# A fused interaction network and MLP: new plans for the order of tiles and side work, an earlier half of x, and constant products in a wait

### What is the reference?

```
e  = stack of 32 table lookups                      # 512 x 32 x 16  (x0)
xk = x0
for W in (W0, W1, W2):                              # W0: 32x32x64; W1, W2: 32x64x64
    xk = relu(einsum('bmd,bhd,mhk->bkd', x0, xk, W))
    outs.append(sum(xk, axis=2))
z = concatenate(outs, axis=1)                       # 512 x 192
h = relu(concatenate([z, dense_ctx]) @ W_top1 + b_top1)
h = relu(h @ W_top2 + b_top2)
y = h @ W_top3
```

### Which lines change?

All four plans get other places and other tiles for GpSimd: in chunk 0 it makes 10 tiles instead of 7, in chunk 1 10 instead of 14, in chunk 2 13 instead of 14, in chunk 3 18 instead of 17. At the start VectorE makes its half of the first x (half_x) ahead of its last four copies into x0b, which become steps ahead of tile 0 of phase (1, 0); ScalarE evicts its half ahead of its first two copies. The spreads on TensorE that feed these copies move with them. TensorE runs products of constants (keep_warm) at two places of chunk 0: one ahead of tile 2 of phase (1, 1), and 14 ahead of tile 0 of phase (2, 1). The first tile of a phase may now be GpSimd's.

```diff
+    def first_by_vector(self, ph):
+        return min(t for t in range(NT) if not self.by_pool(ph, t))
...
-             pool_tiles={(1, 0): (), (2, 0): (), (1, 1): (3, 5, 8, 10, 13), (2, 1): (7, 13)},
-             gathers={(1, 1): (0, 0, 0, 0, 0), (2, 1): (8, 7)},
-             l0_pair1=[((2, 0), 5), ((2, 0), 6), ((2, 0), 7), ((2, 0), 9), ((2, 0), 11), ((2, 0), 13)],
-             x0=((1, 1), 1), split=[((1, 1), 3), ((1, 1), 6)], turn=((1, 1), 9),
-             l0_pair0=[((2, 1), 0), ((2, 1), 0), ((2, 1), 0), ((2, 1), 3), ((2, 1), 5), ((2, 1), 7)],
-             sums={((2, 0), 0): (0, 0), ((2, 0), 8): (1, 0), ((1, 1), 2): (0, 1), ((1, 1), 4): (2, 0), ((2, 1), 6): (1, 1)})
-SPREAD_LATER = [(i, ((1, 0), i // 2 - 2)) for i in range(6, 2 * (NT - SPREAD_V))]
-PAIR1_X0, PAIR1_SPLIT, PAIR1_TURN = ((1, 0), 4), [((1, 0), 8), ((1, 0), 15), ((2, 0), 1)], ((2, 0), 3)
+            pool_tiles={(1, 0): (), (2, 0): (3, 6, 11, 14), (1, 1): (0, 7, 9, 10, 13), (2, 1): (5,)},
+            gathers={(1, 1): (0, 0, 0, 0, 0), (2, 1): (7,), (2, 0): (0, 0, 0, 0)},
+            l0_pair1=[((2, 0), 1), ((2, 0), 2), ((2, 0), 3), ((2, 0), 5), ((2, 0), 6), ((2, 0), 8)],
+            x0=((1, 1), 0), split=[((1, 1), 10), ((1, 1), 12)], turn=((1, 1), 12),
+            l0_pair0=[((2, 1), 1), ((2, 1), 1), ((2, 1), 5), ((2, 1), 5), ((2, 1), 8), ((2, 1), 10)],
+            sums={((2, 0), 0): (0, 0), ((2, 0), 2): (1, 0), ((1, 1), 10): (0, 1), ((1, 1), 6): (2, 0), ((2, 1), 4): (1, 1)})
+SPREAD_V_LATER = [(8, ((1, 0), 0)), (9, ((1, 0), 0)), (10, ((1, 0), 0)), (11, ((1, 0), 0))]
+FILL = [(((1, 1), 2), 0, 1), (((2, 1), 0), 0, 14)]
+SPREAD_LATER = [(6, ((1, 0), 0)), (7, ((1, 0), 0)), (8, ((1, 0), 1)), (9, ((1, 0), 1)), (10, ((1, 0), 2)), (11, ((1, 0), 2)), (12, ((1, 0), 3)), (13, ((1, 0), 3)), (14, ((1, 0), 3)), (15, ((1, 0), 5)), (16, ((1, 0), 6)), (17, ((1, 0), 7)), (18, ((1, 0), 7)), (19, ((1, 0), 9))]
+PAIR1_X0 = ((1, 0), 2)
+PAIR1_SPLIT = [((1, 0), 6), ((1, 0), 15), ((2, 0), 1)]
+PAIR1_TURN = ((2, 0), 0)
 SECOND = Plan(FIRST, phases=[(1, 0), (1, 1), (2, 0), (2, 1)],
-              pool_tiles={(1, 0): (10, 13), (1, 1): (4, 7, 10, 11), (2, 0): (0, 2, 6, 9, 11, 13), (2, 1): (7, 13)},
-              gathers={(1, 0): (11, 5), (1, 1): (1, 0, 0, 0), (2, 0): (0, 0, 0, 0, 0, 0), (2, 1): (8, 7)},
...
+            pool_tiles={(1, 0): (6,), (1, 1): (2, 4, 5, 8), (2, 0): (0, 1, 8, 13), (2, 1): (9,)},
+            gathers={(1, 0): (16,), (1, 1): (9, 0, 0, 0), (2, 0): (0, 1, 6, 0), (2, 1): (8,)},
...
 THIRD = Plan(SECOND, phases=[(1, 0), (1, 1), (2, 0), (2, 1)],
-              pool_tiles={(1, 0): (10, 13), (1, 1): (4, 7, 10, 11), (2, 0): (0, 2, 6, 9, 11, 13), (2, 1): (7, 13)},
-              gathers={(1, 0): (11, 5), (1, 1): (1, 0, 0, 0), (2, 0): (0, 0, 0, 0, 0, 0), (2, 1): (0, 0)},
...
+            pool_tiles={(1, 0): (6, 9), (1, 1): (2, 4, 8, 10, 13, 14), (2, 0): (8, 13), (2, 1): (4, 10, 14)},
+            gathers={(1, 0): (10, 7), (1, 1): (0, 0, 0, 0, 0, 0), (2, 0): (0, 0), (2, 1): (0, 0, 0)},
...
 LAST = Plan(THIRD, phases=[(1, 0), (1, 1), (2, 0), (2, 1)],
-            pool_tiles={(1, 0): (4, 7, 12), (1, 1): (2, 5, 8, 11), (2, 0): (2, 3, 8, 11, 12), (2, 1): (3, 6, 10, 13, 14)},
+            pool_tiles={(1, 0): (6, 11), (1, 1): (0, 5, 6, 10, 13), (2, 0): (1, 4, 7, 11, 14), (2, 1): (1, 3, 6, 9, 12, 14)},
...
-SUM_BEFORE = ((1, 0), 4)
+SUM_BEFORE = ((1, 0), 11)
...
             squares(0, 0)
-            for i in range(2):
-                copy_first(i)
             evict_x(0, 0, 0)
             act.sem_inc(acts_out[0], 1)
-            for i in range(2, 2 * (NT - SPREAD_V)):
+            for i in range(2 * (NT - SPREAD_V)):
...
+            def copy_first(i):
+                t, half, dst, src = first_tile(i, False)
+                dve.wait_ge(x0b_spread_v, i + 1)
+                dve.tensor_copy(dst, src).then_inc(x0b_in[0][t // TG], 12)
...
+                    hooks += [(at, lambda i=i: copy_first(i)) for i, at in SPREAD_V_LATER]
...
-            for i in range(2 * SPREAD_V):
-                t, half, dst, src = first_tile(i, False)
-                dve.wait_ge(x0b_spread_v, i + 1)
-                dve.tensor_copy(dst, src).then_inc(x0b_in[0][t // TG], 12)
+            for i in range(2 * SPREAD_V - len(SPREAD_V_LATER)):
+                copy_first(i)
             dve.wait_ge(z_a_free, RING_A + NT0)
             half_x(0, 0)
...
+            def keep_warm(bank, n):
+
+                if bank == 0:
+                    pe.wait_ge(acts_out[0], 3)
+                else:
+                    pe.wait_ge(x0_copied, 2)
+                for _ in range(n):
+                    pe.matmul(acc[:, bank, :], ident, spread_sb[:, 0:GRP // P, :].rearrange("p t k -> p (t k)"),
+                              start=True, stop=True)
...
+                    hooks += [(at, lambda i=i: spread_first(i, False)) for i, at in SPREAD_V_LATER]
                     hooks += [(at, lambda i=i: spread_first(i, True)) for i, at in SPREAD_LATER]
+                    hooks += [(at, lambda bank=bank, n=n: keep_warm(bank, n)) for at, bank, n in FILL]
```

More of the change, by code:

```diff
@@ L84 @@
-             sums={((2, 0), 0): (0, 0), ((2, 0), 8): (1, 0), ((1, 1), 2): (0, 1), ((1, 1), 4): (2, 0), ((2, 1), 6): (1, 1)})
-SPREAD_LATER = [(i, ((1, 0), i // 2 - 2)) for i in range(6, 2 * (NT - SPREAD_V))]
-PAIR1_X0, PAIR1_SPLIT, PAIR1_TURN = ((1, 0), 4), [((1, 0), 8), ((1, 0), 15), ((2, 0), 1)], ((2, 0), 3)
-SECOND = Plan(FIRST, phases=[(1, 0), (1, 1), (2, 0), (2, 1)],
-              pool_tiles={(1, 0): (10, 13), (1, 1): (4, 7, 10, 11), (2, 0): (0, 2, 6, 9, 11, 13), (2, 1): (7, 13)},
-              gathers={(1, 0): (11, 5), (1, 1): (1, 0, 0, 0), (2, 0): (0, 0, 0, 0, 0, 0), (2, 1): (8, 7)},
[L90 to L93, removed]
@@ L94 @@
-THIRD = Plan(SECOND, phases=[(1, 0), (1, 1), (2, 0), (2, 1)],
-              pool_tiles={(1, 0): (10, 13), (1, 1): (4, 7, 10, 11), (2, 0): (0, 2, 6, 9, 11, 13), (2, 1): (7, 13)},
-              gathers={(1, 0): (11, 5), (1, 1): (1, 0, 0, 0), (2, 0): (0, 0, 0, 0, 0, 0), (2, 1): (0, 0)},
[L97 to L100, removed]
+            pool_tiles={(1, 0): (), (2, 0): (3, 6, 11, 14), (1, 1): (0, 7, 9, 10, 13), (2, 1): (5,)},
@@ new lines @@
+FILL = [(((1, 1), 2), 0, 1), (((2, 1), 0), 0, 14)]
[3 more added lines that the diff above has]
+PAIR1_TURN = ((2, 0), 0)
+SECOND = Plan(FIRST, phases=[(1, 0), (1, 1), (2, 0), (2, 1)],
+            pool_tiles={(1, 0): (6,), (1, 1): (2, 4, 5, 8), (2, 0): (0, 1, 8, 13), (2, 1): (9,)},
+            gathers={(1, 0): (16,), (1, 1): (9, 0, 0, 0), (2, 0): (0, 1, 6, 0), (2, 1): (8,)},
+            l0_pair1=[((1, 0), 1), ((1, 0), 5), ((1, 0), 6), ((1, 0), 8), ((1, 0), 9), ((1, 0), 10)],
+            x0=((1, 1), 1), split=[((1, 1), 9), ((1, 1), 11)], turn=((2, 1), 1),
+            l0_pair0=[((2, 1), 4), ((2, 1), 5), ((2, 1), 6), ((2, 1), 6), ((2, 1), 9), ((2, 1), 9)],
+            sums={((1, 0), 10): (0, 0), ((1, 1), 5): (0, 1), ((1, 1), 9): (1, 0), ((2, 1), 8): (1, 1), ((2, 1), 14): (2, 0)})
@@ new lines @@
+THIRD = Plan(SECOND, phases=[(1, 0), (1, 1), (2, 0), (2, 1)],
+            pool_tiles={(1, 0): (6, 9), (1, 1): (2, 4, 8, 10, 13, 14), (2, 0): (8, 13), (2, 1): (4, 10, 14)},
+            gathers={(1, 0): (10, 7), (1, 1): (0, 0, 0, 0, 0, 0), (2, 0): (0, 0), (2, 1): (0, 0, 0)},
+            l0_pair1=[((1, 0), 0), ((1, 0), 3), ((1, 0), 7), ((1, 0), 8), ((1, 0), 8), ((1, 0), 9)],
+            x0=((1, 1), 3), split=[((2, 0), 3), ((2, 0), 9)], turn=((2, 0), 8),
+            l0_pair0=[((2, 1), 1), ((2, 1), 3), ((2, 1), 4), ((2, 1), 9), ((2, 1), 9), ((2, 1), 10)],
+            sums={((1, 0), 10): (0, 0), ((1, 1), 12): (0, 1), ((1, 1), 11): (1, 0), ((2, 1), 13): (1, 1), ((2, 1), 10): (2, 0)})
@@ L101 @@
 LAST = Plan(THIRD, phases=[(1, 0), (1, 1), (2, 0), (2, 1)],
-            pool_tiles={(1, 0): (4, 7, 12), (1, 1): (2, 5, 8, 11), (2, 0): (2, 3, 8, 11, 12), (2, 1): (3, 6, 10, 13, 14)},
+            pool_tiles={(1, 0): (6, 11), (1, 1): (0, 5, 6, 10, 13), (2, 0): (1, 4, 7, 11, 14), (2, 1): (1, 3, 6, 9, 12, 14)},
             gathers={},
-            l0_pair1=[((1, 0), 1), ((1, 0), 3), ((1, 0), 4), ((1, 0), 5), ((1, 0), 9), ((1, 0), 10)],
-            x0=None, split=[], turn=None, l0_pair0=[],
-            sums={((1, 0), 6): (0, 0), ((1, 1), 3): (0, 1), ((1, 1), 8): (1, 0), ((2, 0), 15): (1, 1), ((2, 1), 11): (2, 0)})
+            l0_pair1=[((1, 0), 0), ((1, 0), 2), ((1, 0), 4), ((1, 0), 5), ((1, 0), 7), ((1, 0), 7)],
@@ L107 @@
+            x0=None, split=[], turn=None,
+            l0_pair0=[],
+            sums={((1, 0), 10): (0, 0), ((1, 1), 8): (0, 1), ((1, 1), 12): (1, 0), ((2, 1), 11): (1, 1), ((2, 1), 14): (2, 0)})
 PLANS = [FIRST, SECOND, THIRD, LAST]
-SUM_BEFORE = ((1, 0), 4)
+SUM_BEFORE = ((1, 0), 11)
 AN = 2 * NT0
@@ L651, in chunk @@
                         k = count.vector[ph, t]
-                        if t == 0 and first and (layer - 1, p) in SHARED[1:]:
+                        begins = t == count.first_by_vector(ph)
```

(7 more changed lines are left out.)

### What did one profiled run look like?

How to read it: one execution, slowest core, us unless ns; L and a number is a source line. 1 busy time by engine, 2 the same in 40 slices (tenths; PEclk the granted TensorE clock), 3 DMA queues, 4 the chain that set the end, 5 groups by cost and what they waited for, 6 DMA issues and landing times.

```text
span 400.3 us, 4249 instructions
## 1 busy us (share of the span) xinstructions
PE 336.9 (84%) x1476; PEld 103.9 (26%) x1476; DVE 315.7 (79%) x285; ACT 157.3 (39%) x236; POOL 249.9 (62%) x184
## 2 busy tenths in 40 slices
PE   0035978699769599999899989698999999899997
PEld 0031212122213133232232323232323232222242
DVE  3621697998585689989999779699997997999910
ACT  0125346524622626365434453463433628041022
POOL 3877777760258887876877788868740424857700
PEclk9999989979989699999999999899999999999999
DMA  9501004997079999970199999921999999202000
GB/s 167 75 6 20 7 9 121 286 269 197 0 228 288 247 273 260 255 183 29 76 284 278 275 253 262 237 67 35 276 254 262 258 269 269 62 0 80 0 0 0
DMA packets 23965, 64.24 MB, mean 160 GB/s; under 512 B 12644, under 2 KB 16488, under 8 KB 16712
## 3 DMA queue, kind: packets, MB, share of 16 engines
q1 hardware_dynamic: 11784, 59.63, 56.0%
q10 hardware_dynamic: 8064, 3.29, 4.2%
q0 software_dynamic: 4096, 1.06, 2.4%
HBM read 62.90 MB, written 1.05 MB: 160 GB/s over the span
## 4 chain that ended last, share of the span: by engine, by line
PE 57%; DVE 15%; POOL 11%; issue 9%; ACT 4%; DMA 1%; ACTq 1%; SPq 0%; DVEq 0%; POOLq 0%
PE acc L752 45%; DVE z_v L663 10%; POOL z_g L329 4%; POOL rows L305 4%; PE x_ps L718 3%; POOL z_g L322 2%; DVE features L600 2%; PE q_ps L861 2%; ACT x_pool L412 2%; PE q_ps L718 2%; PE q_ps L746 1%; DVE rows L580 1%; PE x_ps L848 1%; DMA z_g<-base_first 1%; PE q_ps L697 1%
## 5 line engine op out<-in xcount | busy, mean ns | idle before, releaser
L663 DVE TENSOR_TENSOR z_v<-x_ps,x0b 128x1024 f32<-128x1024 f32 x204 | 235.8, 1213 | 24.4 <-PE acc L752 16.3
L752 PE MATMUL acc<-z_v,w_sb 128*64 128x512 f32 x836 | 207.7, 614 | 17.1 <-DVE z_v L663 9.7
L322 POOL TENSOR_TENSOR z_g<-x_pool,x0b 128x1024 f32<-128x1024 f32 x52 | 125.9, 2434 | 86.6 <-PE acc L752 35.7
L305 POOL DMA_INDIRECT rows<-table,ids_all x96 | 91.1, 949 | 27.8 <-issue 26.4
L752 PEld LDWEIGHTS acc<-z_v,w_sb 128*64 128x64 f32 x836 | 56.6, 140 | 143.2 <-issue 89.0
L752 PE MATMUL acc<-z_g,w_sb 128*64 128x512 f32 x208 | 55.4, 615 | 5.5 <-POOL z_g L322 5.4
L412 ACT ACTIVATE x_ps<-acc 64x512 f32<-64x512 f32 x58 | 33.1, 570 | 58.5 <-PE acc L752 58.0
L329 POOL DMA_INDIRECT z_g<-table,ids_first x32 | 32.7, 1021 | 14.8 <-issue 9.4
L752 PE MATMUL acc<-z_a,w_sb 128*64 128x512 f32 x140 | 38.5, 634 | 0.0
L412 ACT ACTIVATE x_pool<-acc 64x512 f32<-64x512 f32 x60 | 35.5, 592 | 1.5 <-DVE x_ps L630 0.6
L408 ACT ACTIVATE z_a<-x_ps 128x1024 f32<-128x1024 f32 x21 | 21.5, 1026 | 36.0 <-PE acc L752 31.6
(11 more groups left out here) (67 smaller groups left out, 123.7 us busy)
## 6 DMA issues: line engine op xcount, KB each, us to landing
x0b<-x_dram SPq DMA_DIRECT2D x56, 512.0 KB, 15.5
x0b<-x_dram SPq DMA_DIRECT2D x112, 256.0 KB, 16.9
rows<-table,ids_all POOLq DMA_INDIRECT x96, 7.8
w_sb<-w ACTq DMA_DIRECT2D x8, 128.0 KB, 5.3
x_dram<-x_t ACTq DMA_DIRECT2D x6, 128.0 KB, 1.9
z_g<-table,ids_first POOLq DMA_INDIRECT x32, 2.3
x0b<-w_top SPq DMA_DIRECT2D x1, 512.0 KB, 3.8
x0b<-w ACTq DMA_DIRECT2D x1, 256.0 KB, 4.6
```

What stands on the lines that cost most here:

```text
L305: pool.indirect_dma_start(rows[:, f, :], None, table, bass.IndirectOffsetOnAxis(ids_all[:, c, f:f + 1], 0)).then_inc(gathered, 16)
L322: pool.tensor_tensor(z_g[:, k % RING_G, :], x_pool[:, p, :], x0b[:, p, t, :], ALU.mult).then_inc(z_g_made, 1)
L663: dve.tensor_tensor(z_v[:, k % RING_V, :], x_ps[:, p, :], x0b[:, p, t, :], ALU.mult).then_inc(z_v_made, 1)
L752: last = pe.matmul(acc[grp * K:(grp + 1) * K, p, :], w, z[:, grp * GRP:(grp + 1) * GRP], start=start, stop=stop)
```

### How fast was the old version?

| | |
|---|---|
| time before, median of 3 | 403.86 us (401.1 to 406.35) |
| profiled execution: time, span | 402.12 us, 400.3 us |
| TensorE (PE) busy | 336.9 us, 84% |
| VectorE (DVE) busy | 315.7 us, 79% |
| GpSimd (POOL) busy | 249.9 us, 62% |
| ScalarE (ACT) busy | 157.3 us, 39% |
| the chain that ended last, by engine | PE 57%, DVE 15%, POOL 11%, issue 9%, ACT 4% |
| VectorE's copies into x0b (L675) | 12, mean 686 ns |
| gathers (L305, issue on GpSimd) | 96, mean 949 ns |
| mean granted TensorE clock | 0.97 |

### What happened to the run time?

The kernel now needs 3.3% less time.

The changed kernel took 388.99 us (median; 387.53 to 391.8), the kernel before 402.98 us beside it. The ratio is 0.967, with a 95% interval of 0.964 to 0.971: faster by 3.3%, or 13 to 14 us. The profiled execution took 387.5 us with a span of 385.5 us, 14.8 us less than the 400.3 us of before. TensorE was idle for 53.1 us of it (385.5 less 332.4 us busy), against 63.4 us before (400.3 less 336.9).

The account below looks back on a forecast made before the run. VectorE's products fill most of its time and TensorE is nearly full from about 140 us. Chunk by chunk, 6 - 1.5 + 3 + 1.5 = 9 us saved, from 403.9 to 395 us, range 387 to 403 us.

Parts of the forecast that it names:

- The slower outcome: Late GpSimd tiles 3 and 6 hold up chunk 0, VectorE limits chunk 1, nothing won: 413 us; chance of slower 0.06.
- the first chunk: Chunk 0, where TensorE idles 10.4 us between 100 and 140 us: 6 us saved.
- VectorE's side work in phase (1, 1): Chunk 0: sums and splits move from tiles 2 to 6 to tiles 6 to 12; 5.5 us taken.
- The gap ahead of phase (1, 1): Chunk 0: TensorE stops 4.8 us until pair 1's layer 0 is evicted; earlier layer 0 counted as 1.5 us.
- The 2.5 us at GpSimd's tile 3: Chunk 0, phase (2, 0): GpSimd busy with gathers until 87.9 us, so TensorE should wait some 2.5 us.
- The copies between half of x and the first product: Start of the kernel: four copies put ahead of the first product cost about 1 us.
- The constant products: Chunk 0: they only fill a wait; no gain counted.
- The second chunk: Four products go from GpSimd to VectorE, 4.8 us more on an engine with little slack: 1.5 us lost.
- The third chunk: From 240 to 260 us TensorE idles 3.1 us behind GpSimd gathers; moving them up saves 3 us.
- The last chunk: One more tile goes to GpSimd: 1.5 us saved.
- TensorE is nearly full from about 140 us on: After chunk 0's idle stretch, TensorE is nearly full from about 140 us, so little can be won there.

### Why the prediction came true, and which of its steps did not

The prediction was 395 us (387 to 403), faster by 9 us; the change made it faster by 14 us, 388.99 us. Direction and range were right, the size of the gain was not. The slower outcome that it described, with late GpSimd tiles 3 and 6 in the first chunk and VectorE as the limit of the second, did not come; its losses of 2.5 us twice and 4.8 us add up to 413.7 us, not 413.

**The main cause.** The kernel is faster because TensorE waits less, and works less at the lower clock behind its waits, while the work stayed as it was. Its idle time fell from 63.4 to 53.1 us and its busy time from 336.9 to 332.4 us, though 3.6 us of constant products are new in it. By the traces 9.1 us came from the first chunk (6.7 and 6.8 in two other executions with the same first chunk), 3.1 from the third, 4.0 from the last, and 0.1 from the second; 6, 3, 1.5 and a loss of 1.5 were forecast. With the new first chunk alone the kernel took 398.3 us, 2 us of which were a wait for gathers that had to be moved for that run. So about half of the gain lies in the first chunk, and it needs two parts of the plan at once. With VectorE's sums and splits of phase (1, 1) put back to its first tiles the kernel lost 6 us of the 13 to 14, and the first chunk took 111.1 us instead of 100.4 (109.5 before the change). With layer 0 of pair 1 put back to tiles 5 to 13 of phase (2, 0) it lost over 8 us. Neither part was tried alone on the kernel before, and GpSimd's new tiles in the first chunk were not tried apart from them.

Of the 9.1 us, 5.4 lie in phase (1, 1), 1.7 in the gap ahead of it, 1.7 between its end and the end of the chunk, which the prediction had not priced, and 0.3 before the gap. In the kernel before, these are the waits of TensorE between 100 and 140 us (us in total, times, longest):

```profile
PE x_ps L718 <- ACT z_a L408: 4.1, 1, 4.1
PE acc L752 <- DVE z_v L663: 4.0, 2, 3.6
PE acc L752 <- ACT x_pool L412: 2.3, 1, 2.3
```

In the changed kernel, the same stretch:

```profile
PE acc L773 <- POOL z_g L330: 0.9, 1, 0.9
PE x_ps L729 <- ACT z_a L416: 0.8, 1, 0.8
PE acc L773 <- ACT x_pool L420: 0.8, 1, 0.8
```

**VectorE's side work in phase (1, 1): right in size, with a part of the cost unnamed.** The prediction gave 5.5 us to moving sums and splits from tiles 2 to 6 to tiles 6 to 12. The phase, from TensorE's first product to the end of its last, went from 22.1 to 16.7 us, and moving the side work back alone cost 6 us. But in the kernel before only 4.0 us of TensorE's idle time lay in this phase. A part of the rest is the lower clock behind the wait (0.76 on average from 115 to 122 us), which the prediction did not name. Nor is it only the work itself that costs: with the side work put back a sum waited 1.2 us and a split 2.8 us for ScalarE, and VectorE, which works in program order, made no product meanwhile.

**The gap ahead of phase (1, 1): misread.** The prediction said that TensorE stopped at 102.99 us and started at 107.81 us. It took that from the chain of waits, which leaves TensorE at 102.99 us because layer 0's last product then released the eviction. TensorE itself worked on, at other tiles; its timeline in the kernel before:

```profile
104.52 1.03 PE L752 MATMUL acc<-z_v,w_sb 128*64 128x512 f32 x4
107.81 1.08 PE L752 MATMUL acc<-z_v,w_sb 128*64 128x512 f32 x4 [2.27 <-ACT x_pool L412]
```

The gap was 2.27 us, not 4.8, and 1.7 us of it went, close to the 1.5 us that were counted. In the Trainium skill, Perfetto Trace Analysis, section Optimization Strategy, the advice is to look for the gaps between the slices of the engine itself and then for what blocks it; this case agrees, with 2.27 us found that way against 4.8 us read from the chain.

**The 2.5 us at GpSimd's tile 3: not there.** The prediction charged a wait for this tile, held by the gathers, against the early layer 0. In the changed kernel TensorE's last product ahead of this tile ends at 92.04 us and the tile starts at 92.14 us: layer 0's steps fill the time. With layer 0 put back to tiles 5 to 13 the wait was 4.10 us. So the early layer 0 was worth over 8 us in this plan and not the 1.5 us that were counted: gap, tile 3 and the clock behind them together. The terms do not add, as each of the two undoings alone takes most of the first chunk's gain.

**The copies between half of x and the first product: charged 1 us, no cost measured.** VectorE's first product does come 2.1 us later after layer 0. With the old order put back TensorE waited 2.78 us at GpSimd's tile 3 of phase (2, 0) instead, and the phase ended 56.7 us after layer 0, against 57.0. The ratio to the kernel before was 0.965 (0.958 to 0.972) against 0.967, so a cost or gain of 1 us can't be excluded.

**The constant products: right.** The prediction gave them nothing, and without them the kernel took 388.98 us against 388.99. They do hold the clock: without them it fell to its lower level after 3.96 us of idle time, and phase (2, 1) took 23.1 us instead of 22.2, a difference that the time of the kernel does not show. In the Trainium skill, TensorE: Matmul & The Clock Gate, section HAM oscillation, waits between bursts of matmuls are said to throttle the clock, so that the next burst starts slow; the trace agrees, with a granted clock of 0.81 against 1.00 in the 9 us behind the wait. But TensorE was not the limit there: VectorE was busy for 8.94 of those 9 us.

**The second chunk: 1.5 us lost by the prediction, 0.1 us won.** Four products did move to VectorE, 4.8 us, but 4.5 of them came out of its idle time in that chunk, which fell from 6.1 to 1.6 us. And a wait that the sum had left out is gone: in the kernel before, TensorE stood still for 1.89 us until 232.5 us, for a GpSimd tile behind 7 gathers.

**The third chunk: right in kind, and partly by luck in size.** 3 us were forecast and 3.1 measured. The wait of 3.13 us at 257 us for a GpSimd tile behind gathers is gone. But in this execution VectorE also waited 1.43 us for a load of x0b. In three other executions with the same plan and no such wait in this chunk it took 74.6 or 74.7 us instead of 76.1, so there the gain was 4.6 us. This was read from traces; the plan of the third chunk was not tried alone.

**The last chunk: 1.5 us forecast, 4.0 measured, the term with the largest share missing.** The prediction counted GpSimd's one more tile. But the plan also moves tiles between phases: VectorE makes 32 products instead of 34 in the last three phases, where it was the limit, and 14 instead of 13 in the first, where it had slack. Those three phases took 42.1 us instead of 46.5. The chain of the changed kernel shows TensorE in one unbroken run there:

```profile
336.33 31.17 PE acc L773 x144
```

That is 36 tiles of four records, 0.866 us each, so 48 tiles take 41.6 us: VectorE no longer sets the pace. With the old last plan alone put back the kernel took 393.78 us, 3 to 5 us more. The prediction also held that TensorE is nearly full from about 140 us on, so that little can be won there; 7.1 us were won there. Its busy time hid the room: for the 48 tiles of these three phases it was busy for 43.9 of 46.5 us before and for 41.5 of 42.1 us after, at a granted clock of 1.00 in both.

### What carries over to other kernels?

Where engines run in program order, move work that waits for a third engine (a sum, a split) behind enough products to fill the ring, and put independent work where a late tile is known to arrive. Count an engine's load by the phase in which it is the limit, not by the whole chunk. Read the length of a wait from the waiting engine's own timeline; the chain of waits tells what released it, not how long it stood still.

### What did the runs show of the hardware that was not expected?

The loads of x0b can hold VectorE up, and differ between executions of the same plan. In the changed kernel's own profile VectorE waited for one of them in the third chunk, which took 76.1 us (VectorE's timeline):

```profile
262.07 4.62 DVE L676 TENSOR_TENSOR z_v<-x_ps,x0b 128x1024 f32<-128x1024 f32 x4 [1.43 <-DMA x0b<-x_dram]
```

Without the constant products such a wait there was 2.0 us and the chunk took 76.9 us; three executions without one took 74.6 or 74.7 us. With the old last plan VectorE waited 3.0 us for loads in the last chunk.

And the clock at the start differs between executions with the new order of half of x. The granted clock was 0.92 and 0.91 in the two windows from 45 to 65 us of the changed kernel, whose first chunk took 100.4 us, and 0.82 and 0.67 in the same windows with the old last plan put back, whose first chunk is the same and took 102.6 us. With the old order of half of x it was 1.00 and 0.83 in the kernel before and 1.00 in both windows in another kernel; with the new order and layer 0 put back late it was 1.00 in both too. What decides it was not tried.
